# Context products in steps of two key blocks, sixteen probability slots and a new order of steps in an attention and mixture tower

**Trace summary.** The page is one execution under the profiler, slowest core; times in us unless marked ns, Lnnn a source line. Parts: engine busy times, 40 slices in busy tenths (PEclk is TensorE's granted clock), DMA queues, the critical chain, the costliest instruction groups (busy, mean ns, idle before and its releaser), DMA issues. The chain is left out here.

```text
span 308.3 us, 5714 instructions; the slowest of 8 cores (305.2 to 308.3 us)
## 1 busy us (share of the span) xinstructions
PE 282.7 (92%) x2005; PEld 138.3 (45%) x2005; DVE 226.3 (73%) x570; ACT 164.1 (53%) x279; POOL 135.5 (44%) x266
## 2 busy tenths in 40 slices
PE   6986849999999989999999999999999989899993
PEld 5973612222263224244324433442546664486752
DVE  3488984565577878697977988786486999876755
ACT  1124236777746895555788646557842461324360
POOL 4844279111146314827211266560047665362534
PEclk9997997999999999999999999999999999999998
DMA  6700000000000000000000000000000000000000
GB/s 161 237 0 1 3 1 0 4 1 1 3 0 3 1 1 4 0 3 0 1 3 1 2 2 4 1 2 1 1 2 2 0 2 17 3 3 17 0 19 17
DMA packets 5811, 4.03 MB, mean 13 GB/s; under 512 B 3128, under 2 KB 5496, under 8 KB 5656
## 3 DMA queue, kind: packets, MB, share of 16 engines
q1 hardware_dynamic: 5656, 3.48, 4.2%
q10 hardware_dynamic: 128, 0.20, 0.3%
HBM read 3.05 MB, written 0.52 MB: 12 GB/s over the span
## 5 line engine op out<-in xcount | busy, mean ns | idle before, releaser
L818 ACT ACTIVATE probs<-s_bank,exp_scale 128x512 f32<-128x512 f32 x128 | 81.2, 684 | 49.5 <-PE s_bank L1441 48.9
L1085 DVE TENSOR_REDUCE neg_max<-m_bank 128x2 f32<-128x1020 f32 x64 | 78.1, 1220 | 33.0 <-PE m_bank L1291 32.6
L1457 PE MATMUL c_bank<-probs,xn 128*64 128x512 f32 (+1 forms) x256 | 67.4, 618 | 0.0
L1441 PE MATMUL s_bank<-z_all,xt 64*128 64x512 f16 x384 | 53.0, 382 | 0.8 <-ACT probs L818 0.4
L707 POOL TENSOR_TENSOR z_all<-z_whole,z_all 128x512 f16<-128x512 f32 x16 | 19.0, 1186 | 58.2 <-ACT z_whole L793 49.4
L697 POOL TENSOR_TENSOR ln_r<-ln_var,minus_half 128x4 f32<-128x4 f32 x16 | 17.2, 1078 | 47.1 <-DVE ln_var L1026 47.1
L1291 PE MATMUL m_bank<-xt,z_all 64*128 64x510 f16 x128 | 25.2, 390 | 6.6 <-DVE neg_max L1085 6.3
L1313 PE MATMUL s_bank<-idb 128*128 128x128 bf16 x300 | 25.4, 247 | 1.6 <-POOL idb L612 1.6
L1441 PEld LDWEIGHTS s_bank<-z_all,xt 64*128 64x128 f16 x384 | 15.3, 95 | 25.7 <-issue 9.4
L1457 PEld LDWEIGHTS c_bank<-probs,xn 128*64 128x64 f32 (+1 forms) x256 | 13.6, 135 | 26.8 <-issue 25.3
L1313 PEld LDWEIGHTS s_bank<-idb 128*128 128x128 bf16 x300 | 22.3, 113 | 4.5 <-POOL idb L612 1.6
(11 more groups left out here) (237 smaller groups left out, 497.1 us busy)
## 6 DMA issues: line engine op xcount, KB each, us to landing
wide<-wide_pack SPq DMA_DIRECT2D x1, 1164.0 KB
x_in<-x SPq DMA_DIRECT2D x4, 256.0 KB, 7.4
w_raw<-lin_pack SPq DMA_DIRECT2D x1, 400.0 KB
out<-out_sb SPq DMA_DIRECT2D x4, 96.0 KB
z_all<-shift_rows SPq DMA_DIRECT2D x16, 2.0 KB
sum_rows<-context SPq DMA_DIRECT2D x16, 4.0 KB
attn_in<-attn_pack ACTq DMA_DIRECT2D x1, 192.0 KB, 4.2
out<-out_sb SPq DMA_DIRECT2D x4, 31.5 KB
```

Source lines behind the costliest of these rows:

```text
L818: a.activation(probs[m % PROBS][:], s_bank[m % 2][:], ACT.Exp, scale=exp_scale[:, h:h + 1]).then_inc(probs_ready.sem, 1)
L1085: v.tensor_reduce(neg_max[:].rearrange("p (q s t) -> p q s t", q=PAIRS, s=2)[:, p, :, t], m_pair[:, :, 0:T], axis=AX, op=ALU.max, negate=T ...
L1441: last = t_.matmul(s_bank[s][:], xt1[b % 2][half(s), x_part, columns(j)], z_all[half(s), p, z_part, :], start=n == 0, stop=n == 2, skip_gr ...
L1457: last = t_.matmul(c_bank[s * D:(s + 1) * D, :], xn1[b % 2][0:keys, j, :], probs[(2 * q + s) % PROBS][0:keys, :], start=j == 0, stop=j == ...
```

**Old kernel.**

- median of 3 runs: 309.66 us (308.58 to 309.93)
- profiled execution: 309.78 us
- its span, slowest core: 308.3 us
- spans of all cores: 305.2 to 308.3 us
- mean granted clock of TensorE, core 1: 0.986
- TensorE busy: 282.7 us (92%)
- VectorE busy: 226.3 us (73%)
- ScalarE busy: 164.1 us (53%)
- GpSimd busy: 135.5 us (44%)
- 128 exponentials of 128x512: 81.2 us, 684 ns each
- 64 reductions for the maxima: 78.1 us, 1220 ns each
- context products: 67.4 us
- score products: 53.0 us

**Computes.**

```python
xq, kq = sign(x), sign(kernel)                                # +1 or -1
h = (conv(xq, kq, taps=3, 'VALID') + bias - mean) * rsqrt(var + 1e-3) + beta      # 512 -> 510 rows, 64 columns
# attention of 8 heads, rank 32
q, k = einsum('btd,hrd->bhtr', x, Q), einsum('bud,hrd->bhur', x, K)               # x = layernorm(h)
attn = softmax(einsum('bhtr,bhur->bhtu', q, k) / 8)
h = h + einsum('bhtd,hde->bte', einsum('bhtu,bud->bhtd', attn, x), VO)
# mixture of 8 experts, each row by its best one, over gelu(x @ W1 + b1)
h = h + probs[best] * (gelu(x @ W1 + b1) @ Wd[best] + bd[best])                   # x = layernorm(h)
# causal attention with relu instead of softmax, divided by the row number
h = h + ((relu(causal(x Wq^T (x Wk^T)^T)) / rows) @ (x Wv^T)) @ Wo^T              # x = layernorm(h)
# router to the best two of six experts of three layers
h = h + sum(weight_of_2 * expert_out_of_2)                                        # x = layernorm(h)
```

**Change tried.** Context products are issued in steps of two key blocks, so a pair of heads has two context steps and not four, and there are 16 probability slots for 8. The batch-norm column is loaded ahead of the attention weights on ScalarE's queue. `x` is loaded with the four rows of a partition next to each other (2 KB pieces, where the four pieces were 512 bytes each), and ScalarE puts the columns in order when it copies the turned `x`. The signs of sequences 1 to 3 are taken on GpSimd. The store of a sequence is two steps with a wait each. All step tables are new; the products of `warm` are 273 where they were 300. In the diff below the tables are cut to their beginnings.

```diff
-PROBS = 8
+PROBS = 16
...
-warm@0.30 fold_heads@0.0 warm@0.3 xq@0 warm@0.14 spread_bn@0 conv@0 fold_heads@0.1 xq@1 warm@0.10 conv@1 warm@0.9
-turn_head_peaks@0 warm@0.24 xt1@0 spread_heads@0 turn_wo@0 warm@0.3 z@0.0 warm@0.6 max@0.0 z@0.1 xq@2 max@0.1 z@0.2
-spread_weights@0 warm@0.5 max@0.5 warm@0.5 scores@0.0 max@0.6 scores@0.1 ctx@0.0 max@0.7 scores@0.2 ctx@0.1 max@0.8
-shift@0.1 scores@0.3 z@1.0 ctx@0.2 max@0.9 scores@0.4 ctx@0.3 max@0.10 scores@0.5 ctx@0.4 max@0.11 scores@0.6
...
+warm@0.50 fold_heads@0.0 warm@0.5 xq@0 spread_bn@0 conv@0 fold_heads@0.1 xq@1 warm@0.10 conv@1 warm@0.6
+turn_head_peaks@0 warm@0.14 xt1@0 spread_heads@0 warm@0.10 z@0.0 turn_wo@0 warm@0.4 max@0.0 z@0.1 warm@0.4 max@0.1
+z@0.2 warm@0.4 max@0.2 fold_model@0 warm@0.11 max@0.3 warm@0.22 shift@0.0 max@0.4 warm@0.28 scores@0.0 max@0.5
+scores@0.1 max@0.6 z@0.3 max@0.7 scores@0.2 max@0.8 shift@0.1 xq@2 scores@0.3 max@0.9 ctx@0.0 max@0.10 scores@0.4
+xt1@1 turn_weight_peaks@0 max@0.11 scores@0.5 max@0.12 z@1.0 shift@0.2 scores@0.6 max@0.13 ctx@0.1 max@0.14
+scores@0.7 spread_weights@0 max@0.15 scores@0.8 ctx@0.2 max@1.0 scores@0.9 z@1.1 max@1.1 scores@0.10 shift@0.3
+max@1.2 scores@0.11 max@1.3 ctx@0.3 max@1.4 scores@0.12 ctx@0.4 scores@0.13 max@1.5 shift@1.0 z@1.2 scores@0.14
...
-heads_first@0.0 heads_first@0.1 signs@0 kernel_signs@0 signs@1 conv@0 moments1@0 centre1@0 heads_peak@0 parts1@0
-heads_tops@0 conv@1 moments1@1 heads_split@0.0 heads_split@0.1 centre1@1 signs@2 max@0.0 wo_turned@0 parts1@1
-max@0.1 signs@3 max@0.2 weight_peaks@0 max@0.3 shift@0.0 weight_tops@0 max@0.4 weight_scales@0 max@0.5
-causal_scales@0 max@0.6 max@0.7 shift@0.1 max@0.8 max@0.9 max@0.10 max@0.11 shift@0.2 max@0.12 max@0.13 max@0.14
-max@0.15 shift@0.3 max@1.0 max@1.1 max@1.2 max@1.3 shift@1.0 max@1.4 max@1.5 max@1.6 max@1.7 shift@1.1 sums@0
...
+heads_first@0.0 heads_first@0.1 kernel_signs@0 signs@0 conv@0 moments1@0 centre1@0 heads_peak@0 parts1@0
+heads_tops@0 conv@1 heads_split@0.0 heads_split@0.1 max@0.0 max@0.1 wo_turned@0 max@0.2 max@0.3 shift@0.0 moments1@1
+max@0.4 weight_peaks@0 max@0.5 max@0.6 max@0.7 shift@0.1 max@0.8 centre1@1 max@0.9 parts1@1 max@0.10 weight_tops@0
+max@0.11 shift@0.2 max@0.12 max@0.13 max@0.14 max@0.15 weight_scales@0 max@1.0 shift@0.3 max@1.1 max@1.2 max@1.3
...
-consts@0 root1@0 vo_first@0 root1@1 z_low@0.0 z_low@0.1 z_low@0.2 z_low@0.3 split_rows@0 split_mixture@0
-split_weights@0 z_low@1.0 z_low@1.1 z_low@1.2 z_low@1.3 vo@0.0 vo@0.1 vo@0.2 vo@0.3 root1@2 root2@0 z_low@2.0
...
+signs@1 root1@0 signs@2 z_low@0.0 z_low@0.1 consts@0 root1@1 z_low@0.2 vo_first@0 signs@3 z_low@0.3 split_rows@0
+z_low@1.0 split_mixture@0 z_low@1.1 split_weights@0 z_low@1.2 vo@0.0 vo@0.1 vo@0.2 vo@0.3 root2@0 root1@2 z_low@1.3
...
-        contexts_ready = signal("contexts_ready", SLOTS // 2)
+        contexts_ready = signal("contexts_ready", BLOCKS // 2)
...
@@ -541,7 +540,7 @@
 
             with nc.allow_non_contiguous_dma(reason="rows of a sequence go to its blocks' partitions"):
                 def load_x(b):
-                    sp.dma_start(x_in[:, b], x[b].rearrange("(n p) c -> p n c", p=P)).then_inc(x_loaded[b], 16)
+                    sp.dma_start(x_in[:, b], x[b].rearrange("(p n) c -> p n c", n=NB)).then_inc(x_loaded[b], 16)
 
                 load_x(0)
                 sp.dma_start(conv_in_w[:], conv_pack).then_inc(conv_weights_in, 16)
@@ -577,10 +576,15 @@
 
             def store(b, k):
 
-                out_ready.wait_all(sp, b)
-                sp.dma_start(out[b, 0:T - TAIL, :].rearrange("(n p) c -> p n c", p=P),
-                             out_sb[b % 2][:, 0:NB - 1, :]).then_inc(stored[b % 2].sem, 16)
-                sp.dma_start(out[b, T - TAIL:T, :], out_sb[b % 2][0:TAIL, NB - 1, :]).then_inc(stored[b % 2].sem, 16)
+                if k == 0:
+                    out_ready.wait(sp, b, NB - 3)
+                    out_ready.wait(sp, b, NB - 2)
+                    sp.dma_start(out[b, 0:T - TAIL, :].rearrange("(n p) c -> p n c", p=P),
+                                 out_sb[b % 2][:, 0:NB - 1, :]).then_inc(stored[b % 2].sem, 16)
+                else:
+                    out_ready.wait(sp, b, NB - 1)
+                    sp.dma_start(out[b, T - TAIL:T, :],
+                                 out_sb[b % 2][0:TAIL, NB - 1, :]).then_inc(stored[b % 2].sem, 16)
 
             steps = {"rows": move_rows, "sums": move_sums, "shift": move_shift, "store": store}
             for what, b, k in steps_of(SP_STEPS):
@@ -698,6 +702,12 @@
                                     ALU.pow).then_inc(factor_ready[which].sem, 1)
                 return step
 
+            def signs(b, k):
+
+                pool.wait_ge(x_loaded[b], 16)
+                pool.wait_ge(x_turned.sem, x_turned.at(b - 1))
+                g.tensor_scalar(x_sign[:], x_in[:, b], 0.0, 0.5, ALU.is_ge, ALU.subtract).then_inc(later_signs.sem, 1)
+
             def head_low(b, k):
 
                 pool.wait_ge(heads_whole_in.sem, heads_whole_in.at(b, k))
@@ -742,7 +752,7 @@
                     pool.wait_ge(stored[b % 2].sem, stored[b % 2].at(b // 2 - 1, 1))
                 tree(po_out, o_tmp[k % 2], E1, h3[b % 2][:, k], out_sb[b % 2][:, k], out_ready.sem(b, k))
 
-            steps = {"consts": more_consts, "split_rows": split_rows, "vo_first": vo_first_off,
+            steps = {"consts": more_consts, "signs": signs, "split_rows": split_rows, "vo_first": vo_first_off,
                      "split_weights": split_weights, "split_mixture": split_mixture, "z_low": head_low, "vo": add_heads,
                      "y": add_mixture, "o": add_out, **{f"root{i}": inverse_root(i) for i in (1, 2, 3, 4)}}
             for what, b, k in steps_of(POOL_STEPS):
@@ -751,8 +761,8 @@
         @block.scalar
         def _(act):
             a = nc.scalar
+            act.dma_start(bn_col[:], bn_pack).then_inc(bn_in, 16)
             act.dma_start(attn_in[:], attn_pack).then_inc(attn_weights_in, 16)
-            act.dma_start(bn_col[:], bn_pack).then_inc(bn_in, 16)
 
             act.wait_ge(identities_made, 1)
             a.activation(table_loader[:], idb[:, 0:1], ACT.Exp)
@@ -769,8 +779,14 @@
             def after(signal_, b, k, back=1):
                 return (signal_.sem, signal_.at(b - back, k)) if b >= back else None
 
-            x_columns = turned("xq", x_turned, lambda b: xq_t[:, 0:T_IN], T_IN, BF16, x_turned_in,
-                               lambda b: after(conv_done, b, 0))
+            def x_columns(b, k):
+                act.wait_ge(x_turned.sem, x_turned.at(b))
+                if b >= 1:
+                    act.wait_ge(conv_done.sem, conv_done.at(b - 1))
+                a.activation(xq_t[:, 0:T_IN].rearrange("c (q n) -> c n q", n=NB),
+                             bank("xq", b)[:].bitcast(BF16)[:, 0:T_IN].rearrange("c (n q) -> c n q", n=NB),
+                             ACT.Copy).then_inc(x_turned_in.sem, 1)
+
             rows1 = turned("xt1", rows1_turned, lambda b: xt1[b % 2][:].rearrange("p c t -> p (c t)"), 1024, F16, rows1_in,
                            lambda b: after(scores_ready, b, BLOCKS - 1, back=2))
             rows2 = turned("xt2", rows2_turned, lambda b: xt2[:], 512, F16, rows2_in,
@@ -810,7 +826,7 @@
 
             def exp(b, m):
                 act.wait_ge(scores_ready.sem, scores_ready.at(b, m // 2))
-                past = contexts_ready.back(b, m // 2, PROBS // 2)
+                past = contexts_ready.back(b, m // 4, PROBS // 4)
                 if past:
 
                     act.wait_ge(contexts_ready.sem, contexts_ready.at(*past))
@@ -820,7 +836,7 @@
 
             def context_out(b, p):
 
-                act.wait_ge(contexts_ready.sem, contexts_ready.at(b, NB * p + NB - 1))
+                act.wait_ge(contexts_ready.sem, contexts_ready.at(b, 2 * p + 1))
                 if b >= 2:
 
                     act.wait_ge(attended.sem, attended.at(b - 2, NB - 1))
@@ -1038,7 +1054,7 @@
                     w, d_ = ln[which - 1], dst(b)
                     if which == 1 and b >= 2:
 
-                        dve.wait_ge(contexts_ready.sem, contexts_ready.at(b - 2, SLOTS // 2 - 1))
+                        dve.wait_ge(contexts_ready.sem, contexts_ready.at(b - 2, BLOCKS // 2 - 1))
                     dve.wait_ge(factor_ready[which].sem, factor_ready[which].at(b))
                     if b >= 1:
 
@@ -1059,9 +1075,6 @@
 
             def signs(b, k):
                 dve.wait_ge(x_loaded[b], 16)
-                if b >= 1:
-
-                    dve.wait_ge(x_turned.sem, x_turned.at(b - 1))
                 v.tensor_scalar(x_sign[:], x_in[:, b], 0.0, 0.5, ALU.is_ge, ALU.subtract).then_inc(signs_ready.sem, 1)
 
             def batch_norm(b, k):
@@ -1358,7 +1371,10 @@
 
             def turn_x(b, k):
                 pe.wait_ge(identities_made, 1)
-                pe.wait_ge(signs_ready.sem, signs_ready.at(b))
+                if b == 0:
+                    pe.wait_ge(signs_ready.sem, signs_ready.at(b))
+                else:
```

(58 more changed lines are left out.)

84 lines of the change are left out of this document (25 added, 59 removed).

**After the run.** New time over old: 0.973, so faster.

The changed kernel took 301.23 us (301.09 to 301.44), the kernel before 309.8 us on the same chip: ratio 0.973, 95% interval 0.970 to 0.976. The profiled execution took 301.09 us, with a span of 299.4 us on core 6.

A forecast was written before the change was run, and what follows sets the result against it. TensorE's work with the loop of scores and exponentials binds the kernel from first exponentials to last scores; 3.3 (joined steps) + 3 (waits) + 3 (start) + 1 (head), less 2 (collisions), is 8.3 of 309.7 us: 301.5 us, range 295.5 to 308.

The forecast's parts named there:

- the start and the loads: Ahead of the first scores: 3 us from set-up moved behind more maxima, about 1 us from batch-norm column and 2 KB pieces.
- the score loop: A block's scores, two exponentials (1.26 us), then the next scores, which wait for both as there is one pair of banks.
- joined context steps: Context products: 54 separate groups become 32, each joined pair saves 0.15 us, 22 x 0.15 = 3.3 us.
- filled waits: Gaps without context products: sixteen slots let scores run ahead, other steps fill a third of 10 us of waits, 3 us.
- collisions: A deduction of 2 us from the summed gains of 3.3 + 3 + 3 + 1 us.
- the end: Last sequences and split store: nothing that could be counted.
- partly given back: Start: of the 3 us for weight and causal scales and later signs, some is lost where the moved work lands.
- the two waits of TensorE behind the first scores: Start: TensorE waits 2.06 and 2.18 us for maxima, as VectorE does weight and causal scales between them.
- the step from "more slots" to "less waiting": Score loop: sixteen probability slots let scores run ahead, so other stages' steps fill gaps without context products; 3 us.
- Loads and batch norm: Head: the earlier batch-norm column and the 2 KB pieces give about 1 us.
- The way to the other side: Score loop: long context steps hold the scores, ScalarE idles 0.5 us x 32, none refilled; about 312 us; slower 0.10.

**Why the prediction was right, and where its sum was not.**

The forecast was 301.5 us, and the kernel took 301.23 us. The total is right; most of the terms behind it are not, and that they cancel so closely is luck. The prediction had 4 us for the start and the loads, 4.3 us for the score loop (3.3 for joined context steps, 3 for filled waits, less 2 for collisions) and nothing for the end. On the median core the measured shares are 6.9 us ahead of the first scores, 0.7 us from there to the last score product and 2.2 us behind it; the slowest core, which the time is taken from, gained 8.6 us in all.

**The main cause is the start.** On the median core the first score products begin at 31.2 us where they began at 38.1 us, and from there to the last score product it takes 186.4 us against 187.1. Two things made the start earlier. The prediction had the first, the set-up of the late weights (peaks, tops and scales of their values on VectorE), which now stands behind the first maxima: from TensorE's fourth block of maxima to the product of the first shift it takes 2.4 us instead of 4.2. The prediction had 3 us for this set-up and the causal scales, "partly given back"; it counted the two waits of TensorE behind the first scores, 2.06 and 2.18 us, and left out that the peaks also stand ahead of the first shift. The second it did not have: between the first and the fourth block of maxima TensorE no longer turns `x` of the third sequence and the rows of the second nor makes the last head of the first, and the wait of 2.49 us for VectorE ahead of them is gone. This takes 5.1 us instead of 8.8. That the second is the larger part is read from the traces; no run moved those steps alone.

With the set-up of the late weights put back ahead of the first maxima, and all else as changed, the first scores began at 36.6 us, the stretch behind stayed 186.4 us, and the kernel was 1.6% (5.0 us) slower. So a later start reaches the end one for one in the new order. The 5.0 us are more than the set-up was worth in the change: 3.7 us of this run's delay lie between the shift and the first scores, where the kernel before lost nothing (2.3 us before and after, 6.0 us here). There TensorE waited 1.31 us, and 28 filling products took 3.17 us at a granted clock of 0.50 instead of 1.74 us. The other way round, with the set-up moved late in the kernel before, the first scores came 2.1 to 2.8 us sooner, of 6.9. The causal scales, 3 us of VectorE near the second scores, were not put back in any run.

**The joined context steps: mechanism right, their gain partly covered.** The prediction gave 0.15 us for each of 22 groups saved, 3.3 us. The traces give 0.2 us (0.09 into a group, 0.10 out of it). With every second pair of steps taken apart again there were 11 groups more, and TensorE's products took 2.4 us more, which confirms the price. The whole kernel was 4.3 us slower then, as half of the loss was waiting. In the changed kernel the stretch from the 25th score step to the last is 3.5 us shorter than before (122.2 us for 125.7), and with every second pair apart it is 126.9 us. The first 24 steps take 2.8 us more than before (63.7 us for 60.9): steps of TensorE that lay ahead of the first scores now lie among them (the last head of the first sequence, the turned `x` of the third, the rows of the second, the two weight steps), some 2 us by their durations. That they explain the rest of the 2.8 us is not shown.

**Filling the waits: no gain over the whole stretch.** The prediction took 3 us from score products that would wait less for exponentials. Waiting in the stretch of the scores, counted as what lies above the shortest time between two products, was 13.5 us before and 14.1 us after, with an uncertainty of some 2 us. The step that failed is the one from "more slots" to "less waiting". How much of the 3.5 us gained behind the 25th score step is waiting and how much the joined steps was not taken apart.

**Loads and batch norm: no gain.** The prediction gave 1 us to the 2 KB pieces and the earlier batch-norm column. With both put back, and with them the plain copy of the turned `x`, the kernel took 300.61 us, ratio 0.968 against 0.973, so together they gain nothing and may cost 0.5%. ScalarE's reordering copy takes 1.31 us for 0.60, and `x` came later on the slowest cores: signs of the first sequence began at 7.1 to 9.4 us, with the parts put back at 6.3 to 7.2 us. The first scores then came 1.1 us sooner, but the stretch behind them took 0.8 us more: an earlier start does not reach the end one for one, as the later one did. The Trainium skill, "DMA: Bandwidth & Descriptors", Specifications, names 512 bytes as the smallest transfer for line rate; pieces of 512 bytes are at that size already, and no gain from 2 KB showed here.

**The end: missed.** The prediction gave nothing to the last sequences. Behind the last scores every core was 2.2 us shorter. The split store is not the cause: the last two store issues come at 305.52 and 305.94 us before, 0.3 us behind VectorE's last addition, and at 296.87 and 297.30 us after, again 0.3 us behind it. What remains is the new order there, with 30 products of `warm` fewer. At the 0.056 us from one such product to the next in the trace, 30 are 1.7 us, an estimate that holds if none of them lay in a wait; which of the two it is was not tried.

**The way to the other side was real, and its price too low.** The prediction named long context steps that hold up ScalarE, 0.5 us x 32, as the strongest way to be slower, and put it at about 312 us. Its own terms give more: 309.7 us, plus 16, less the 10.3 us of gains, is 315.4 us. With the pairs alone in the old order of steps the kernel took 324.2 us, 4.4% slower, and waiting in the stretch of the scores rose from 13.5 to 29.8 us. TensorE's waits for exponentials went from 0.4 to 8.6 us, and those for maxima from 5.0 to 8.7 us. What keeps this from the changed kernel is the new order: waiting is 14.1 us with the same pairs.

**Neither part alone gives the result.** The late set-up moved behind the first maxima in the kernel before, with GpSimd's list adapted, put the first scores at 36.0 us and the 17th score step 4.5 us ahead on the core compared, and nearly all was lost before the 25th: the first `vo` products waited 1.8 us for GpSimd's splits of the late weights into high and low halves, and on three of the eight cores they then ran in part at the clock's lower level (0.58 over 4 us on one of them). The kernel took 310.7 us, no faster than before. In this run GpSimd ended the splits at 85.9 us, in the changed kernel at 74.4 us. The step that was lost is a queue behind the one that was moved. That run had its own positions for the set-up, so it shows that an early start can be lost, not that the old order could never keep it.

The parts do not add up to the whole as single effects. What is shown is what each costs when it is put back in the changed kernel: 5.0 us for the place of the set-up (with the waits and the lower clock that this brought there), 11 us for the pairs with their places (4.3 us for half of them), about zero for the loads.

**What to carry to other kernels.**

Set-up and work for later sequences belong behind the first unit of the main loop on every engine of their chain: move it on one engine alone and the next queue (here GpSimd's splits, then the first product that reads them) takes the gain back. Joining short steps of an engine saves the switch at their borders, but a longer step holds up the loop that runs through it; count the gap that the loop allows (here 1.37 us, from the first context product to the end of the exponentials, 70.91 to 72.28 us in the kernel before, against a step of 1.87 us) and have work ready for the gaps that become empty. To judge a reordering, compare when marked steps start (first, 17th, 25th, last) and not busy shares: the gain and the place where it is lost stand there directly. Do the same for the run that puts a part back: here 3.7 us of its 5.4 us lay in a place where neither of the two kernels had lost anything.

**What the runs showed of the hardware.**

A change of the shape that TensorE's array is used in (64*128 for scores and maxima, 128*64 for context products, 128*128 for most others) costs time at both borders: 0.309 us for 0.215 from a score product into a context product, 0.53 for 0.43 out of it. The Trainium skill, "TensorEngine Tiling (Array Packing)", Key Properties, says that changing the tiling mode drains TensorE; the trace agrees, with 0.09 to 0.10 us a switch. Between scores and maxima, which have one shape, there is none: 0.215 to 0.225 us. It is not the height alone: between context products and 128*128 products, both over all 128 rows, the times are the same 0.53 us out and 0.309 us in.

After TensorE had waited 1.8 us for GpSimd's splits it was granted 1.2 GHz and not 2.4 for some of the next products (0.58 over 4 us on core 0): 3.67 us for 16 of them instead of 2.05. There the wait cost nearly as much again as it lasted. The same wait, in the same execution, left five of the eight cores at 2.05 us. The kernel before shows a lower clock behind its waits of 2.06 and 2.18 us, a granted clock of 0.59 from 47 to 51 us:

```profile
47.00:51.00 4.00, 4.00 (x17) 0.81 (x15) 1.54 (x3) 1.80 (x5) 3.57 (x6) 0.59 0.00 1
```

There a context step takes 1.65 us for 1.08. After the change the waits are under 1.3 us each and the granted clock is 1.00 from 30 to 270 us. With the set-up put back in the changed kernel, waits of 2.27 and 1.31 us stood ahead of 4 us at a granted clock of 0.50.

ScalarE's copy of 128x512 bf16 out of a bank takes 0.60 us in order and 1.31 us when it reorders columns by four.
